# Two attention layers with routed experts on one core: counting of chosen experts and epsilon on POOL, PE's products and DVE's reads in another order

## The chip, the cores and the metric

One core of one Trainium2 chip. The metric is the device time of one execution in microseconds. Of the kernel before, three runs were timed; one further execution was profiled.

## The reference

Sixteen blocks of 128 tokens with 256 features run through two layers. Each layer is a cross attention and an expert network, both added to the residual stream `x`:

```python
x = x + xattn0(layernorm(x), ctx, ctx)          # 16 heads of 16, softmax over 128 keys
x = x + ffn0(layernorm(x))                      # 8 of 32 experts, and a shared one
x = x + xattn1(layernorm(x), ctx, ctx, mask)
x = x + ffn1(layernorm(x))                      # 2 of 8 experts
```

The router of layer 0 takes a sigmoid of 32 logits, adds a bias, scores eight groups of four by the sum of their best two, keeps four groups, picks the best eight experts in them and weighs them by their sigmoids, normalised. The shared expert is `(silu(h @ sg) * (h @ su)) @ sd`. The router of layer 1 takes a softmax of eight logits and keeps the best two. Each layer norm is `(x - mean) / sqrt(var + 1e-5)`.

## The kernel before

The kernel runs four stages, one behind the other: attention and routing of layer 0, the experts of layer 0, attention and routing of layer 1, the experts of layer 1. Only the two attention stages are touched by the change. What an attention stage hands on is a list per expert in HBM: each token's normed row, written by POOL's indirect transfers ("scatters") to the place that the token has among those that chose the same expert.

A tile is 128 tokens, so there are 16. Each of the engines PE, DVE, ACT, POOL and SP has its own `attention(l)` with a `body(i, ...)` that is one step. Step `i` does the scores and softmax of tile `i`, the first norm, keys and queries of tiles `i + 1` to `i + 3`, the output product and second norm of tile `i - 1`, the transposes of the normed rows of tile `i - 2`, the router of tile `i - 3`, and ranks, places and scatters of tile `i - 4`. `on[k]` says whether tile `i + k` exists. Steps 4 to 11 run as a loop of two rounds of four steps, the others are written out. The order of each engine's work in a step is that of its `body`, and engines wait for one another by semaphores; nothing else orders them.

The parts that the change and the prediction speak of:

- **POOL.** `power` (L413) takes the power -0.5 of the variance plus epsilon, `vare`, in one column, into `rstd`, for three norms: number 0 is the norm ahead of the attention, 1 the one behind it, 2 (layer 1 alone) the one of the experts. `index` (L418) copies the positions `pos` that DVE gives into `gpos` and drains; `scatter` (L423) waits for the positions and issues one transfer per chosen expert, eight in layer 0 and two in layer 1. Line 454 adds the output bias to `x`. Lines 446 to 449 apply gamma and beta in layer 1, with a drain between. A `drain` lets the next instruction start only when the ones before it are through.
- **DVE.** `maxima` (L753) takes the negated maximum of four heads per group; in layer 1 the mask is applied first, so a group takes two instructions (L758, L760), in layer 0 one. `places_read` (L720) reads the ranks and the logits that PE put into bank `VO`, `norm` (L655) applies a norm, `variance` (L649) makes mean and variance, with the addition of epsilon on line 653. `route0` (L674) and `route1` (L708) are the routers. `slots_of` (L728) counts, for each chosen expert of a token, how many chosen ones stand at or behind it: a copy, five shifted adds and a last addition. `places` (L736) calls it and makes the positions (L745), after a wait until the scatters of the tile before have landed. Each small instruction is followed by a drain.
- **PE.** `scores` (L966), `values` (L958, probabilities by values, one of four groups), `turn_probs` (L978, transposes of the probabilities), the router and rank products (L1002 to L1007), the shared product of layer 0 (L1014, L1070), the `combine` of layer 1 (L942, eight matmuls in two halves that add up the expert outputs of a token), the value product (L1028) and output product (L1049) into bank `VO`, query and key products (L1059, L1078) into bank `QK`, and the transposes of the normed rows (L1085, L1088).
- **ACT.** Exponentials (`exps`), copies of the turned probabilities (`probs_back`), of the values, and of the transposed rows (`both`), and the bias and scale of keys (L526) and queries (L565).
- **SP.** Loads of context, expert weights and slots, each behind the product that frees its buffer (L298, L301).

Of the kernel before, what the change touches and what calls it, by code (L numbers as in the profile page):

```python
# [18 lines left out]
ALU = mybir.AluOpType  # L19
# [3 lines left out]
P = 128  # L23
# [64 lines left out]
def build(nc, a, out):  # L88
    ctx = ExitStack()
    with ctx:  # L90
# [83 lines left out]
        vare = sb("vare", [P, 3])  # L174
        rstd = sb("rstd", [P, 3])
# [221 lines left out]
        def _(pool):  # L397
# [3 lines left out]
            pool.memset(vv[:, :, DK:VW], 1.0).then_inc(sem("consts"), 1)  # L401
            pool.memset(gsc[:], -BIG).then_inc(sem("consts"), 1)
# [20 lines left out]
            def scatter(l, t, rows, part):  # L423
                if part == 0:
                    pool.wait_ge(sem(f"pos{l}"), t + 1)
                    index(gpos[:, 0:TOPN[l]], pos[:, 0:TOPN[l]])
                for k in range(part * TOPN[l] // 2, (part + 1) * TOPN[l] // 2):
                    pool.indirect_dma_start(out=lists[l], out_offset=bass.IndirectOffsetOnAxis(ap=gpos[:, k:k + 1], axis=0),  # L428
                                            in_=rows[:, 0:ROWS[l]], in_offset=None).then_inc(sem(f"scat{l}"), 16)

            def attention(l):
                pool.wait_ge(sem("bo"), l + 1)
                if l == 1:
                    pool.wait_ge(sem("w1_in"), W1_IN)

                def body(i, half, quad, on):
                    rows = hrows[quad]
                    if on[2]:
                        power(l, 0, i + 2)
                    if l == 0:  # L440
                        if on[-4]:
                            scatter(0, i - 4, rows, 0)
                    elif on[-2]:
                        t, turned = i - 2, hrows[(quad - 2) % 4]
                        pool.wait_ge(sem("hn"), t + 1)
                        pool.tensor_copy(turned[:, D:D + 1], con[:, bass.ds(t + C_TOK, 1)])
                        pool.tensor_tensor(turned[:, 0:D], turned[:, 0:D], gamma[:], ALU.mult)
                        pool.drain()
                        pool.tensor_tensor(turned[:, 0:D], turned[:, 0:D], beta[:], ALU.add).then_inc(sem("hb1"), 1)
# [5 lines left out]
                    if l == 1 and on[-4]:  # L455
                        scatter(1, i - 4, rows, 0)
                        scatter(1, i - 4, rows, 1)
                    if on[-1]:
# [804 lines left out]
```

## Time and profile before

| | us |
|---|---|
| three timed runs | 1324.95, 1327.46, 1331.28 |
| median of them | 1327.46 |
| the profiled execution | 1326.12 |
| its span, first to last instruction | 1324.3 |
| PE busy in it | 1074.3 |
| DVE busy | 622.9 |
| POOL busy | 486.0 |
| ACT busy | 468.1 |

In it the attention of layer 0 takes from about 13 to 362 us, its experts to 660, the attention of layer 1 to 1031, its experts the rest. PEld is PE's loading of weights. Views of the trace: the windows give for a stretch its length, each engine's busy time with the number of instructions, the clock that was granted to PE as a share of full speed, and the share and rate of the DMAs. The timeline gives start, duration, engine, line, operation, output and inputs, the count of merged instructions, and in brackets how long the engine stood idle before it and what ended that. "issue" is time in which it waited for nothing that the trace shows. The groups give count, total busy time, mean nanoseconds of one, and the idle time before them. The chain of waits follows back, from the last instruction, what released each.

### The profile page before, as it was taken

How to read it: one execution, taken by the hardware profiler on the slowest of the kernel's cores; microseconds unless marked ns; L12 is line 12 of the kernel's file. 1: busy time of each engine (PE TensorE's matmuls, PEld its weight loads, DVE VectorE, ACT ScalarE, POOL GpSimd, SP SyncE). 2: the span in 40 equal slices, each digit the busy share in tenths (PEclk: the TensorE clock that was granted, in tenths of full speed). 3: DMA queues.
4: the chain of work that ended last, by engine and by line, in shares of the span. 5: the costliest groups of instructions: out<-in, count | busy, mean ns of one | idle time of the engine just before them, and what ended most of it. 6: DMA issues, size and time to landing. Idle time of an engine off the chain costs nothing.

```text
span 1324.3 us, 25861 instructions
## 1 busy us (share of the span) xinstructions
PE 1074.3 (81%) x6792; PEld 913.1 (69%) x6793; DVE 622.9 (47%) x2325; ACT 468.1 (35%) x1251; POOL 486.0 (37%) x675
## 2 busy tenths in 40 slices
PE   4898788875259999999768888788775599999995
PEld 3777577763147777777657777677664599999995
DVE  2367667764425565665535556465664111111111
ACT  2665555540022222222226545445541122222221
POOL 2115555555515555555501233233324122222221
PEclk9999999996579999999989989889875699999998
DMA  6323443432554444444453323232211566666666
GB/s 231 105 79 135 139 139 125 142 110 82 178 165 157 156 151 156 155 152 158 149 191 116 100 97 129 77 127 87 82 37 38 158 181 181 181 185 182 184 179 187
DMA packets 98224, 184.17 MB, mean 139 GB/s; under 512 B 15696, under 2 KB 61648, under 8 KB 95696
## 3 DMA queue, kind: packets, MB, share of 16 engines
q1 hardware_dynamic: 75504, 131.30, 32.4%
q0 software_dynamic: 19776, 48.98, 11.7%
q10 hardware_dynamic: 2880, 3.17, 0.7%
q8 instruction: 24, 0.39, 0.1%
q14 instruction: 40, 0.33, 0.1%
HBM read 124.66 MB, written 60.83 MB: 140 GB/s over the span
## 4 chain that ended last, share of the span: by engine, by line
PE 33%; issue 33%; POOL 17%; DVE 5%; ACT 4%; DVEq 2%; DMA 2%; ACTq 1%; POOLq 1%; SPq 1%
PE ps L939 15%; POOL lists L428 8%; PE ps L933 5%; POOL acc L486 4%; PE ps L1147 4%; PE ps L947 3%; DVE negmax L760 3%; PE ps L963 3%; POOL slots L476 2%; PE ps L981 2%; ACT probs L506 2%; DVEq L636 2%; PE ps L974 2%; POOL rstd L416 1%; ACTq L264 1%
## 5 line engine op out<-in xcount | busy, mean ns | idle before, releaser
L428 POOL DMA_INDIRECT lists<-hrows,gpos x160 | 157.2, 983 | 73.5 <-issue 73.5
L963 PEld LDWEIGHTS ps<-vv,probsT 128*128 128x128 f32 x1024 | 132.5, 199 | 42.4 <-ACT probsT L498 30.1
L963 PE MATMUL ps<-vv,probsT 128*128 128x17 f32 x1024 | 135.0, 265 | 22.9 <-ACT probsT L498 22.9
L939 PE MATMUL ps<-arena 128*128 (+1 forms) x588 | 143.1, 387 | 12.7 <-DMA arena<-in_wsd 12.7
L476 POOL DMA_INDIRECT slots<-probsT,ids x144 | 140.1, 973 | 33.6 <-issue 33.2
L939 PEld LDWEIGHTS ps<-asT,arena 128*128 128x128 f32 x1184 | 145.8, 194 | 6.9 <-issue 1.9
L939 PE MATMUL ps<-asT,arena 128*128 128x128 f32 x1184 | 146.5, 278 | 2.6 <-DMA arena<-in_w 2.6
L1173 PE MATMUL ps<-arena,probsT 128*128 x576 | 136.2, 379 | 0.0
L939 PEld LDWEIGHTS ps<-arena 128*128 128x128 f32 x588 | 107.2, 192 | 24.8 <-issue 12.3
L981 PE MATMUL ps<-con,probs 128*128 128x128 f32 x512 | 85.2, 292 | 39.6 <-ACT probs L506 39.0
L416 POOL TENSOR_TENSOR rstd<-vare,con 128x1 f32<-128x1 f32 x80 | 44.6, 558 | 185.7 <-DVE vare L653 185.5
L1173 PEld LDWEIGHTS ps<-arena,probsT 128*128 128x128 f32 x576 | 103.9, 190 | 11.1
L981 PEld LDWEIGHTS ps<-con,probs 128*128 128x128 f32 x512 | 63.8, 150 | 60.5 <-ACT probs L506 46.5
L907 DVE TENSOR_SCALAR qT<-ps,now 128x256 f32<-128x256 f32 x36 | 17.4, 484 | 181.0 <-PE ps L1173 181.0
L615 ACT ACTIVATE probsT<-ps 128x512 f32<-128x512 f32 x74 | 44.2, 597 | 160.2 <-PE ps L1173 154.8
L933 PE MATMUL ps<-con,arena 128*128 128x128 f32 x372 | 62.0, 282 | 40.6 <-DMA arena<-lists 26.2
L498 ACT ACTIVATE arena<-ps 128x512 f32<-128x512 f32 x74 | 44.2, 597 | 126.7 <-PE ps L933 126.6
L506 ACT ACTIVATE probs<-probs,negmax 128x128 f32<-128x128 f32 x256 | 81.3, 390 | 21.1 <-DVE negmax L760 19.9
L933 PEld LDWEIGHTS ps<-con,arena 128*128 128x128 f32 x372 | 44.3, 143 | 59.5 <-issue 55.3
L485 POOL TENSOR_TENSOR scrap<-zeros 128x1 f32<-128x1 f32 x36 | 6.6, 183 | 213.6 <-DVE ids L908 213.6
L947 PE MATMUL ps<-arena,con 128*128 128x256 f32 x256 | 72.7, 437 | 13.1 <-DMA arena<-slots 10.3
L506 ACT ACTIVATE probs<-ps,negmax 128x128 f32<-128x128 f32 x256 | 71.7, 389 | 30.1 <-DVE negmax L760 30.1
(208 smaller groups left out, 1827.4 us busy)
## 6 DMA issues: line engine op xcount, KB each, us to landing
arena<-in_w SPq DMA_DIRECT2D x152, 256.0 KB, 2.9
arena<-lists SPq DMA_DIRECT2D x152, 160.0 KB, 2.5
arena<-slots SPq DMA_DIRECT2D x16, 1024.0 KB, 6.3
arena<-in_we SPq DMA_DIRECT2D x16, 768.0 KB, 5.1
arena<-in_w SPq DMA_DIRECT2D x16, 512.0 KB, 4.2
arena<-lists SPq DMA_DIRECT2D x39, 134.0 KB, 2.1
ctxk<-in_ctx SPq DMA_DIRECT2D x32, 128.0 KB, 2.2
ctxv<-in_ctx SPq DMA_DIRECT2D x32, 128.0 KB, 2.4
```

The source lines that it names most:

```text
L416: pool.tensor_tensor(rstd[:, k:k + 1], vare[:, k:k + 1], con[:, C_HALF:C_HALF + 1], ALU.pow).then_inc(sem(f"rstd{l}_{k}"), 1)
L428: pool.indirect_dma_start(out=lists[l], out_offset=bass.IndirectOffsetOnAxis(ap=gpos[:, k:k + 1], axis=0), in_=rows[:, 0:ROWS[l]], in_offs ...
L476: pool.indirect_dma_start(out=slots, out_offset=bass.IndirectOffsetOnAxis(ap=ids0[:, 2 * j + k:2 * j + k + 1], axis=0), in_=yo0[j][:, k * ...
L486: pool.indirect_dma_start(out=acc1, out_offset=bass.IndirectOffsetOnAxis(ap=ids1[:, 0:1], axis=0), in_=yo1, in_offset=None, compute_op=ALU ...
L506: x = act.activation(probs[:, hd, :], src, ACT.Exp, bias=negmax[:, hd:hd + 1])
L933: mm = pe.transpose(dst[:, c * P:(c + 1) * P], src[:, c * P:(c + 1) * P], ident)
L939: mm = pe.matmul(dst, lhs(c), rhs(c), start=c == 0, stop=c == KC - 1)
L947: mm = pe.matmul(QK[:, 0:D], ident, gat0[odd][:, k, :], start=k == 0, stop=k == TOP0 - 1)
L963: mm = pe.matmul(AV[:, hd * VW:(hd + 1) * VW], probsT[:, g % 2, n, :], vv[:, hd, :], start=True, stop=True)
L981: mm = pe.transpose(SC[g][:, n * P:(n + 1) * P], probs[:, g * HG + n, :], ident)
L1147: mm = pe.matmul(ps[6 + j][:, k * D:(k + 1) * D], act0T[j][:, k * P:(k + 1) * P], arena[:, bass.ds(at[k] + KC * 2 * I0, D)], start=True, s ...
L1173: mm = pe.matmul(ps[6][:, 0:D], act1T[:, f * P:(f + 1) * P], arena[:, bass.ds(at + W2AT + f * D, D)], start=f == 0, stop=f == FC - 1)
```

## The change

On POOL, `power` adds epsilon itself, from a new column `epsc`, drains, and then takes the power; DVE's addition on line 653 goes. `power` of norm 0 runs one tile further ahead, and late in the step where it was first. In layer 0 the scatters are cut into two, four and two, with a `power` between the groups; before, four and four. `slots_of` moves from DVE to POOL, in front of the scatters, behind a wait for the tile's picks and a one-column addition. On DVE, `places` of layer 0 moves ahead of the shared product, `route0` is cut in two with the shared expert's addition to `x` between, and two of its instructions are fused into one. In layer 1 the ranks are read behind two of the four groups of maxima. On PE the last values of the tile before move behind router, shared product and the first half of the combine; the third group of values moves behind the shared product, and the key product behind the transposes of the normed rows. ACT's copy of those transposes moves ahead of the keys, one group of exponentials behind the tanh, and one copy of turned probabilities ahead of the queries.

The diff, cut to its core:

```diff
             def power(l, k, t):
                 pool.wait_ge(sem(f"var{l}_{k}"), t + 1)
+                pool.tensor_tensor(vare[:, k:k + 1], stat2[:, k, 1:2], epsc[:], ALU.add)
+                pool.drain()
                 pool.tensor_tensor(rstd[:, k:k + 1], vare[:, k:k + 1], con[:, C_HALF:C_HALF + 1], ALU.pow).then_inc(sem(f"rstd{l}_{k}"), 1)
...
+            def slots_of(t, rows):
+                pool.tensor_copy(above[0][:, 0:E0], picks[0][:, bass.ds(t * E0, E0)])
+                pool.drain()
+                for n in range(5):
+                    pool.tensor_tensor(above[1 - n % 2][:, 0:E0], above[n % 2][:, 0:E0], above[n % 2][:, 1 << n:E0 + (1 << n)], ALU.add)
+                    pool.drain()
+                slot = rows[:, D:].rearrange("p (e n) -> p e n", n=2)[:, :, 1]
+                pool.tensor_tensor(slot, above[1][:, 0:E0], con[:, bass.ds(t + C_SLOT, 1)].to_broadcast([P, E0]), ALU.add)
...
+                power(l, 0, 0)
                 def body(i, half, quad, on):
                     rows = hrows[quad]
-                    if on[2]:
-                        power(l, 0, i + 2)
...
+                    if l == 0:
+                        if on[-4]:
+                            pool.wait_ge(sem("picks0"), i - 3)
+                            pool.tensor_tensor(scrap[:, 3:4], zeros[:, 0:1], zeros[:, 0:1], ALU.add)
+                            slots_of(i - 4, rows)
+                            scatter(0, i - 4, rows, 0, 2)
+                        if on[-1]:
+                            power(0, 1, i - 1)
+                        if on[-4]:
+                            scatter(0, i - 4, rows, 2, 6)
+                        if on[3]:
+                            power(0, 0, i + 3)
+                        if on[-4]:
+                            scatter(0, i - 4, rows, 6, 8)
...
@@ ACT @@
+                    if on[1] or on[-3]:
+                        act.wait_ge(sem(f"eT_mm{l}"), i + 2)
...
+                        both(xhT, on[1], on[-3]).then_inc(sem(f"eT_c{l}"), 1)
                     if on[1]:
                         act.wait_ge(sem(f"k_mm{l}"), i + 2)
...
                     if on[0]:
                         exps(i, 0)
-                        exps(i, 1)
                     if l == 0 and on[-3]:
...
                     if on[0]:
+                        exps(i, 1)
                         probs_back(i, 0)
...
                         exps(i, 3)
+                        probs_back(i, 2)
...
                     if on[0]:
-                        probs_back(i, 2)
                         probs_back(i, 3)
@@ DVE @@
                 link(dve.bn_stats(stat[:, k, 0:6], src))
-                link(dve.bn_aggr(stat2[:, k, :], stat[:, k, 0:6]))
-                dve.tensor_scalar(vare[:, k:k + 1], stat2[:, k, 1:2], EPS, None, ALU.add).then_inc(sem(f"var{l}_{k}"), 1)
+                dve.bn_aggr(stat2[:, k, :], stat[:, k, 0:6]).then_inc(sem(f"var{l}_{k}"), 1)
...
-                link(dve.tensor_scalar(gsc[:, 1, 0:GRP], gsc[:, 1, 0:GRP], BIG, None, ALU.is_equal))
-                link(mul(e1.rearrange("p (g n) -> p g n", n=GSZ), scg,
-                         gsc[:, 1, 0:GRP].unsqueeze(2).to_broadcast([P, GRP, GSZ])))
+                link(dve.scalar_tensor_tensor(e1.rearrange("p (g n) -> p g n", n=GSZ),
+                                              gsc[:, 1, 0:GRP].unsqueeze(2).to_broadcast([P, GRP, GSZ]), BIG, scg,
+                                              ALU.is_equal, ALU.mult))
...
-                if l == 0:
-                    slots_of(t, rows)
...
-                        for g in range(NG):
+                        for g in range(NG if l == 0 else 2):
                             maxima(i, g)
                     if on[-3] or on[-4]:
                         places_read(l, i - 3, on[-4], on[-3])
                         if l == 1 and on[-3]:
                             route1_max()
+                    if on[0] and l == 1:
+                        for g in range(2, NG):
+                            maxima(i, g)
...
                         norm(l, 0, i + 2, xr(i + 2), xn[:]).then_inc(sem(f"xn{l}"), 1)
+                    if on[-4]:
+                        places(l, i - 4)
                     if on[-3] and l == 0:
...
-                    if on[-4]:
-                        places(l, i - 4, hrows[quad])
...
-                    if on[-3]:
-                        (route0, route1)[l](i - 3, hrows[(quad - 3) % 4])
+                    if on[-3] and l == 0:
+                        route0(i - 3)
+                    if on[-3] and l == 1:
+                        route1(i - 3, hrows[(quad - 3) % 4])
...
                         add(xr(i - 4), xr(i - 4), VO[:, 0:D]).then_inc(sem("shared"), 1)
+                    if on[-3] and l == 0:
+                        route0_picks(i - 3, hrows[(quad - 3) % 4])
@@ PE @@
                         scores()
-                    if on[-1]:
-                        values(i - 1, 3)
                     if on[1] or on[-3]:
                         pe.wait_ge(sem(f"eT_c{l}"), i + 2)
...
                         combine(comb_half, 1 - odd, 0)
+                    if on[-1]:
+                        values(i - 1, 3)
...
                         turn_probs(3)
-                        values(i, 2)
...
                         product(VO[:, 0:D], lambda c: sactT[:, c, :], lambda c: wsd[:, c, :]).then_inc(sem("sd_mm"), 1)
-                    if on[2]:
...
+                    if on[0]:
+                        values(i, 2)
...
                         last.then_inc(sem(f"eT_mm{l}"), 1)
+                    if on[2]:
...
+                        mm.then_inc(sem(f"k_mm{l}"), 1)
```

## Rows read from the trace of the kernel before

**Rows 1.** Windows: layer 0 from tiles 0, 8, 12; layer 1, tiles 3 to 15.

```profile
93.38:238.26 144.88, 123.14 (x890) 100.54 (x890) 101.43 (x416) 81.57 (x248) 79.09 (x96) 0.98 0.39 131
238.26:305.47 67.21, 53.71 (x356) 42.34 (x354) 45.27 (x192) 31.85 (x95) 36.91 (x44) 0.92 0.36 122
305.47:349.46 43.99, 18.68 (x49) 10.49 (x50) 22.00 (x114) 2.77 (x9) 24.38 (x29) 0.58 0.25 90
735.24:982.34 247.10, 198.36 (x1349) 171.95 (x1349) 144.76 (x466) 124.29 (x360) 77.87 (x126) 0.90 0.30 98
```

**Rows 2.** Chain of waits from 194 to 235 us, shares by engine and line.

```profile
by line: issue 53.6%; POOL lists L428 44.0%; POOL rstd L416 6.7%; POOL x_res L454 3.6%; POOLq L421 1.2%; POOLq L454 0.2%; POOLq L253 0.1%
```

**Rows 3.** Timeline of POOL, one step of layer 0.

```profile
202.94 0.20 POOL L420 TENSOR_TENSOR gpos<-pos,zeros 128x8 uint32<-128x8 uint32 x1 [4.33 <-DVE pos L745]
204.60 1.04 POOL L428 DMA_INDIRECT lists<-hrows,gpos  x1 [1.46 <-issue]
205.94 0.96 POOL L428 DMA_INDIRECT lists<-hrows,gpos  x1 [0.30 <-issue]
...
209.46 0.74 POOL L454 TENSOR_TENSOR x_res<-x_res,brow 128x256 f32 x1
...
210.91 1.04 POOL L428 DMA_INDIRECT lists<-hrows,gpos  x1 [0.20 <-issue]
...
215.75 0.58 POOL L416 TENSOR_TENSOR rstd<-vare,con 128x1 f32<-128x1 f32 x1
220.47 0.20 POOL L420 TENSOR_TENSOR gpos<-pos,zeros 128x8 uint32<-128x8 uint32 x1 [4.14 <-DVE pos L745]
```

**Rows 4.** Timeline of DVE, the same step.

```profile
198.64 0.41 DVE L657 TENSOR_SCALAR xn<-x_res,stat,rstd 128x256 f32 x1 [1.52 <-POOL rstd L416]
...
200.24 1.26 DVE L644 TENSOR_TENSOR above<-above 128x32 f32<-128x32 f32 x5
...
202.69 0.17 DVE L745 TENSOR_SCALAR pos<-top 128x8 uint32<-128x8 f32 x1 [0.15 <-issue]
...
209.43 0.81 DVE L701 TENSOR_SCALAR hrows<-comb,wsum 128x32 f32<-128x32 f32 x1 [0.43 <-issue]
```

**Rows 5.** Timeline of PE, one step of layer 1.

```profile
861.59 1.15 PE L974 MATMUL ps<-arena,tanh 32*128 32x256 f32 x16
...
864.08 1.97 PE L947 MATMUL ps<-arena,con 128*128 128x256 f32 x8
...
868.56 1.60 PE L939 MATMUL ps<-wat,ctxv 128*128 128x256 f32 x4 [2.08 <-DVE posm L644]
...
869.96 3.12 PE L947 MATMUL ps<-arena,con 128*128 128x256 f32 x8
...
879.88 1.07 PE L963 MATMUL ps<-vv,probsT 128*128 128x17 f32 x8 [0.76 <-ACT probsT L498]
...
882.29 1.15 PE L974 MATMUL ps<-kT,qT 32*128 32x256 f32 x16
```

**Rows 6.** Timeline of DVE, the same step.

```profile
868.25 0.17 DVE L644 TENSOR_TENSOR posm<-ps,con 128x16 f32<-128x16 f32 x1
...
869.26 0.42 DVE L647 TENSOR_TENSOR attn<-ps,rden 128x256 f32<-128x256 f32 x1
...
882.63 0.15 DVE L653 TENSOR_SCALAR vare<-stat 128x1 f32<-128x1 f32 x1
```

**Rows 7.** Windows in that step, the gap and the stretch behind it.

```profile
866.50:868.50 2.00, 0.00 (x0) 0.00 (x0) 1.84 (x4) 0.91 (x3) 0.00 (x0) 1.00 0.96 394
868.50:872.70 4.20, 4.14 (x12) 3.38 (x12) 1.64 (x6) 0.57 (x2) 2.21 (x4) 0.59 0.06 23
```

**Rows 8.** Groups by line: POOL's one-column addition.

```profile
L474 POOL TENSOR_TENSOR scrap<-zeros 128x1 f32<-128x1 f32 x72 | 13.6, 188 | 112.0 <-DVE ids L887 112.0
```

**Rows 9.** Timeline of POOL, layer 1: behind a drain, an addition and a scatter.

```profile
871.37 0.72 POOL L449 TENSOR_TENSOR hrows<-hrows,beta 128x256 f32<-128x256 f32 x1 [0.32 <-issue]
...
875.61 1.06 POOL L428 DMA_INDIRECT lists<-hrows,gpos  x1 [0.80 <-issue]
```

More of the change, by code:

```diff
@@ L174, in build @@
         vare = sb("vare", [P, 3])
+        epsc = sb("epsc", [P, 1])
         rstd = sb("rstd", [P, 3])
@@ L421, in index, with scatter @@
                 pool.drain()
-            def scatter(l, t, rows, part):
-                if part == 0:
+            def scatter(l, t, rows, first, end):
+                if first == 0:
                     pool.wait_ge(sem(f"pos{l}"), t + 1)
                     index(gpos[:, 0:TOPN[l]], pos[:, 0:TOPN[l]])
-                for k in range(part * TOPN[l] // 2, (part + 1) * TOPN[l] // 2):
+                for k in range(first, end):
                     pool.indirect_dma_start(out=lists[l], out_offset=bass.IndirectOffsetOnAxis(ap=gpos[:, k:k + 1], axis=0),
                                             in_=rows[:, 0:ROWS[l]], in_offset=None).then_inc(sem(f"scat{l}"), 16)
+            def slots_of(t, rows):
[6 more added lines that the diff above has]
+                pool.tensor_tensor(slot, above[1][:, 0:E0], con[:, bass.ds(t + C_SLOT, 1)].to_broadcast([P, E0]), ALU.add)
             def attention(l):
@@ L434, in attention @@
                     pool.wait_ge(sem("w1_in"), W1_IN)
+                power(l, 0, 0)
                 def body(i, half, quad, on):
                     rows = hrows[quad]
-                    if on[2]:
-                        power(l, 0, i + 2)
-                    if l == 0:
-                        if on[-4]:
[L442 to L449, printed above, removed]
                     if on[1]:
@@ L672, in output_bias, with route0 @@
                 add(brow[:, l, :], brow[:, l, :], VO[:, 0:D]).then_inc(sem("bo"), 1)
-            def route0(t, rows):
-                e1, s, sc, rep = (rsc[:, n, :] for n in range(4))
-                picks_t = picks[0][:, bass.ds(t * E0, E0)]
+            def route0(t):
+                e1, s, sc = (rsc[:, n, :] for n in range(3))
                 dve.wait_ge(sem("rexp0"), t + 1)
@@ L726, in places_read, with places @@
                 done(add(posm[:, a:b, 0:en], RB[:, a:b, 0:en], plus[:, a:b, 0:en]), f"ranked{l}")
-            def slots_of(t, rows):
-                link(dve.tensor_copy(above[0][:, 0:E0], picks[0][:, bass.ds(t * E0, E0)]))
-                for n in range(5):
-                    link(add(above[1 - n % 2][:, 0:E0], above[n % 2][:, 0:E0], above[n % 2][:, 1 << n:E0 + (1 << n)]))
-                slot = rows[:, D:].rearrange("p (e n) -> p e n", n=2)[:, :, 1]
-                link(dve.tensor_scalar(slot, above[1][:, 0:E0], con[:, bass.ds(t + C_SLOT, 1)], None, ALU.add))
-            def places(l, t, rows):
+            def places(l, t):
                 en, topn = EN[l], TOPN[l]
                 picks_t = picks[l][:, bass.ds(t * en, en)]
-                if l == 0:
-                    slots_of(t, rows)
                 add(picked[l][:], picked[l][:], picks_t)
@@ L1089, in body @@
                         last.then_inc(sem(f"eT_mm{l}"), 1)
+                    if on[2]:
+                        pe.wait_ge(sem(f"ctxk_in{l}"), (i + 3) * 16)
+                        if on[1]:
+                            pe.wait_ge(sem(f"q_c{l}"), i + 2)
+                        elif l == 1:
+                            pe.wait_ge(sem("comb"), i + 4)
+                        for m in range(KC):
+                            mm = product(QK[:, m * P:(m + 1) * P], lambda c: wk[:, c, m * P:(m + 1) * P], lambda c: ctxk[:, c, :])
+                        mm.then_inc(sem(f"k_mm{l}"), 1)
                 if l == 1:
```

49 lines of the change are left out of this document (24 added, 25 removed).

## The prediction

> **What bounds the kernel now.** I looked first at the windows that cut the two attention stages at fixed points [rows 1]. Over eight layer-0 tiles of 18.1 us each, PE is busy 15.4 us per tile, DVE 12.7, ACT 10.2 and POOL 9.9; over twelve layer-1 tiles of 20.6 us each it is PE 16.5, DVE 12.1, ACT 10.4, POOL 6.5. No engine fills its step, so waits set both. The expert stages hold none of the changed code; I leave them as they are.
>
> Layer 0: the chain of waits over two steps [rows 2] runs along POOL: its eight scatters and "issue", which here also holds the time it waits for DVE. POOL's own timeline closes the loop [rows 3]: it copies the positions into its index at 202.94, issues four transfers, adds the bias, takes a reciprocal root, issues four more, and only then takes the root (215.75) that DVE needs for its next norm. DVE stands 1.52 us idle for that root [rows 4], goes on at 198.64 through the norm, the shared-expert product and the counting, and gives the positions at 202.69. So POOL stands 4.33 us while DVE works, and DVE while POOL works: 202.94 to 220.47 is 17.53 us a tile. (Eight tiles at 17.53 leave 4.6 of the 144.88 us over: pauses in the loop that I keep.)
>
> Layer 1: PE is at the front of the path. It starts the value product at 868.56 after 2.08 us idle [rows 5], because the ranks lie in the same bank and DVE reads them (868.25) only behind all four pairs of maxima, which began when the scores ended at 862.74 [rows 5, 6]: 5.5 us, 1.37 a pair. PE then also runs slower. In the idle stretch the granted clock is 1.00, in the 4.2 us behind it 0.59, which is mostly the 1.2 GHz level of the two [rows 7]. The second half of the combine's eight matmuls takes 3.12 us there and the first, ahead of the gap, 1.97 [rows 5]. A third wait, 0.76 us, is for ACT's copy of the turned probabilities at 879.88.
>
> **The change in layer 0.** From DVE go the counting (five adds of 1.26 us [rows 4], a copy and a last add), one router operation and the epsilon additions, and the positions come ahead of the shared product. Between norm and positions lie 3.6 us now; about 0.8 stays. The root for the norm is now taken a step ahead, so the loop above is cut. POOL takes on what DVE gives up, and the question is POOL's own sum. Its prices: a one-column add is 0.19 us [rows 8], a 256-column one 0.72 [rows 9]; a straight line between gives 0.25 for 32 columns. A drain leaves 0.32 us between two operations when two transfers had been issued since the last drain [rows 9]; ahead of a transfer it leaves 0.80 with none issued [rows 9] and 1.46 with eight [rows 3]. So I take 0.08 us for each transfer and 0.16 for the drain alone.
>
> One step of POOL: bias 0.74, the dummy add 0.19; counting, seven operations at 0.25 and six drains at 0.16, with 0.16 for two transfers, 2.87; index 0.20 + 0.80 = 1.00; eight transfers in groups of two, four and two, the first of a group 1.04, the others 0.96 behind 0.30, and 0.20 ahead of the later groups, 9.82; two roots, each with an add and a drain, 2 x (0.19 + 0.16 + 0.57) + 6 x 0.08 = 2.32. Together **16.9 us**, against 17.53. POOL would then hardly wait: the positions need the last scatter landed, while POOL spends 3.8 us on bias and counting. PE's 15.4 busy is the floor below; POOL rules.
>
> Sum: the first positions come about 4 us earlier (the 2.8 us, and part of the 0.76 us wait in the steps before). Eight tiles gain 0.6 each, 4.8. The next four took 16.8 each and go to about 16.2 (no root for a later tile any more, PE near), 2.4. In the last three, 14.7 each now, POOL has nothing else to do, so the counting is exposed: 0.19 + 2.87 + 0.48 for the drain behind eight transfers + 1.00 + 9.86 = 14.4; nothing. Layer 0: **-11 us**.
>
> Bounds. The drain: from nothing (POOL's step 15.6) to 0.80 each, the larger gap there (22.0); I take 0.16, since it stands between two ordinary operations. Of the other edits: the router and shared product right behind the scores wait for ACT's copy of the turns, so those turns go ahead of the key product and ACT makes the copy ahead of the keys; the key product and the scores cover it. The context load that SP queues behind the key product starts one pair of turns later and has a step to land. Scatters stay eight and two per tile. ACT's keys come 0.6 us later; behind that wait only the shared product or the combine on PE, already held by 0.5 us of router. The last value product of the tile before, now behind the router, is awaited by DVE's normalisation, which still has its maxima to do. POOL's wait for the picks can't hold anything, as they precede a root that POOL has taken the step before.
>
> The Trainium skill, "GPSIMD Engine Reference", section "Engine selection", speaks against moving elementwise adds here: VectorE is to do them, being about twice as fast. At 256 columns the rows show 0.72 [rows 9] against 0.42 [rows 6], 1.7 times, and so agree. By its factor an add with its drain would take 0.5 us, POOL's step 17.4 and the whole 6 us more, 1273.
>
> **The change in layer 1.** The ranks are read behind two pairs of maxima, about 2.9 us after the scores, against 5.5. Between scores and ranks PE does router, half the combine, the last values and a turn, now as then: it stood ready at 866.48, 3.7 us after the scores [rows 5]. So the 2.08 us idle goes. What is late next: two pairs of maxima now lie between the ranks and DVE's normalisation of the attention, which PE turns. Up to there DVE does the same work in another order and is done at 869.68, 6.9 us after the scores [rows 6]. PE needs 3.7, the value product of 1.0 and half a combine of 1.97 at full clock, 6.7, with another turn more: I take no wait (bounds: nothing, and two pairs, 2.7). The 0.76 us wait goes, as ACT copies that group ahead of the queries and PE takes it later. At the end of the step DVE is ready at 882.78 and the next scores end at 883.44 [rows 5, 6]; PE loses the 0.76 there and DVE three additions, so DVE stays just ahead. Per tile 2.08 + 0.76 = 2.84 us, in thirteen tiles 37.
>
> Clock: the products at 0.59 cost 3.12 - 1.97 = 1.15 us for the combine half and, at the same ratio, 0.6 for the value product: 1.7 a tile, over some ten tiles 17. Bounds nothing and 17; I take 11, because some slow stretches may stay or move. The longer root (add and drain, 0.35 us, less DVE's dropped addition) has DVE's routing beside it. Layer 1: **-48 us**, a step near 17.
>
> The profiled execution took 1326.1 us, 1.3 below the median of the three runs. 1326.1 - 11 - 48 = **1267 us**.
>
> **Rivals.**
> - *POOL and DVE hold each other up*, 18%. At 209.43 a 32-column operation of DVE took 0.81 us, where its adds of that size take 0.25 [rows 4], and it ended with POOL's bias addition [rows 3]. If each of POOL's six added adds waits for one DVE add of 0.25, POOL's step is 18.4, layer 0 comes out some 6 us slower (eight tiles by 0.9, the others by less, the earlier start taking off 4), and the time is 1326 + 6 - 48 = 1284. Against it: DVE mostly waits for the landing while POOL counts. The Trainium skill, "SBUF — State Buffer", section "Who interferes with whom", has the rule: DVE and GpSimd share a port pair as an exclusive lock. The row agrees, with POOL as the winner.
> - *The wait moves within layer 1*, 10%. The maxima put behind the ranks make PE wait 2 us at the attention turn instead. 0.76 a tile stays, 10 in all, and no clock: 1326 - 11 - 10 = 1305.
> - *It doesn't do what it says*, 5%: ranks arrive late as before since the router waits for ACT, and POOL's sum is 17.5: 1326.
> - *Slower*, 7%: one mechanism, the drain on POOL. At 0.80 each, the eight added drains (six counting, two roots) make the step 22.0, 4.5 above now: twelve tiles 54, the last three 11, the earlier start takes off 4; with layer 1's -48 that is 1339. It decides from 0.7 us per drain. For it: 0.80 is a gap in the rows; against: that gap stands ahead of a transfer.
>
> **How the numbers follow.** My forecast has 60%, its own range 1252 to 1284 (layer 0 from -20, where only PE's floor is left, to -5; layer 1 from -54 to -37). The range of 1250 to 1308 takes in the first two rivals as well. About 0.5%, 6.6 us, is what a measurement tells from no change here: faster 0.88, same 0.05, slower 0.07.
>
> **What would show it.** Right: POOL's line of positions no longer waits for DVE, its step near 16.9 us and gaps of 0.16 between the counting adds; no DVE wait for the root; in layer 1 no PE wait for the ranks, granted clock near 1 behind the first turn, step near 17. Wrong: counting gaps of 0.3 or more, POOL steps above 17.5, or a new PE wait of 2 us at the attention turn.

## The result, and the profile after

| | before | after |
|---|---|---|
| median of 17 runs each | 1330.96 | 1320.8 |
| lowest to highest | 1323.02 to 1340.46 | 1308.55 to 1330.58 |
| the profiled execution | 1326.12 | 1320.02 |
| first layer-0 index copy on POOL | 93.38 | 95.58 |
| last layer-0 index copy | 349.46 | 393.20 |
| first scatter of the layer-0 experts | 387.2 | 428.9 |
| last layer-1 index copy | 1027.5 | 1022.5 |

Times in us. One run of after, 1330.58, fell in a slow state and is left out of the ratio. The ratio after to before is 0.9922, with an interval of 0.99 to 0.9944: faster by 0.8%, where 1267 (4.5%) was forecast, and outside the range of 1250 to 1308. The table shows two large effects of opposite sign. At the first scatter of the layer-0 experts the new kernel is 41.7 us behind. At the last index copy of layer 1 it is 5.0 ahead. So layer 1 gained some 47, and layer 0 lost 42.

The windows after, cut at the same tiles as [rows 1] (length, busy time of PE, PEld, DVE, ACT and POOL, granted clock, DMA share and rate):

```profile
95.58:266.04 170.46, 131.40 (x906) 113.74 (x907) 86.99 (x342) 86.65 (x259) 98.16 (x177) 0.91 0.33 112
266.04:345.80 79.76, 59.47 (x360) 48.43 (x360) 37.16 (x158) 31.70 (x94) 44.42 (x81) 0.82 0.30 103
345.80:393.20 47.40, 18.90 (x53) 10.29 (x52) 17.11 (x94) 2.77 (x9) 30.18 (x54) 0.57 0.23 84
774.23:980.13 205.90, 189.56 (x1349) 169.68 (x1348) 136.62 (x434) 125.08 (x359) 87.26 (x165) 0.91 0.36 117
```

Against [rows 1]: the eight layer-0 tiles take 25.6 us more, the next four 12.6, the last three 3.4; the twelve layer-1 tiles take 41.2 less. In layer 0 POOL is busy 98.16 of 170.46 us. So it isn't short of time for its work: it stands still for the rest.

**Layer 0: where POOL stands.** POOL's timeline of one step after, from one bias addition to the next. Line 432 is now the scatter, 418 the addition of epsilon, 420 the root, 437 to 443 the counting, 424 the index:

```profile
222.03 0.74 POOL L457 TENSOR_TENSOR x_res<-x_res,brow 128x256 f32 x1
...
222.84 0.22 POOL L437 CAST above<-picks 128x32 f32 x1
223.76 0.24 POOL L440 TENSOR_TENSOR above<-above 128x32 f32<-128x32 f32 x1 [0.70 <-issue]
224.15 0.24 POOL L440 TENSOR_TENSOR above<-above 128x32 f32<-128x32 f32 x1 [0.15 <-issue]
...
225.79 0.24 POOL L443 TENSOR_TENSOR hrows<-above,con 128x32 f32<-128x32 f32 x1 [0.22 <-issue]
225.99 0.20 POOL L424 TENSOR_TENSOR gpos<-pos,zeros 128x8 uint32<-128x8 uint32 x1
226.99 1.00 POOL L432 DMA_INDIRECT lists<-hrows,gpos  x1 [0.79 <-issue]
228.29 0.97 POOL L432 DMA_INDIRECT lists<-hrows,gpos  x1 [0.30 <-issue]
229.29 0.20 POOL L418 TENSOR_TENSOR vare<-stat,epsc 128x1 f32<-128x1 f32 x1
231.00 0.61 POOL L420 TENSOR_TENSOR rstd<-vare,con 128x1 f32<-128x1 f32 x1 [1.52 <-issue]
231.81 1.04 POOL L432 DMA_INDIRECT lists<-hrows,gpos  x1 [0.19 <-issue]
...
235.69 0.96 POOL L432 DMA_INDIRECT lists<-hrows,gpos  x1 [0.30 <-issue]
236.68 0.30 POOL L418 TENSOR_TENSOR vare<-stat,epsc 128x1 f32<-128x1 f32 x1
238.76 0.57 POOL L420 TENSOR_TENSOR rstd<-vare,con 128x1 f32<-128x1 f32 x1 [1.78 <-issue]
239.52 1.16 POOL L432 DMA_INDIRECT lists<-hrows,gpos  x1 [0.20 <-issue]
240.99 0.96 POOL L432 DMA_INDIRECT lists<-hrows,gpos  x1 [0.30 <-issue]
241.96 0.74 POOL L457 TENSOR_TENSOR x_res<-x_res,brow 128x256 f32 x1
```

Eight added drains stand in this step, and their gaps are not alike. The drains between the counting adds leave 0.15 us, as forecast, and the last of them 0.22. The first of the counting leaves 0.70; ahead of it the last two scatters have just been issued. The root behind two scatters waits 1.52, the one behind four 1.78. In other steps both are longer, up to 3.58 behind two and 4.34 behind four. The waits of 126 to 292 us (who waits for whom: us in total, times, the longest):

```profile
POOL rstd L420 <- issue: 36.6, 15, 4.3
...
DVE xn L679 <- POOL rstd L420: 23.1, 7, 7.1
DVE pos L762 <- DMA lists<-hrows,gpos: 22.7, 8, 3.3
```

"issue" says that the trace shows no releaser for the root. What releases it can be read from another engine. DVE writes the positions of the next tile only when the scatters of the tile before have landed. Its timeline, one step apart:

```profile
223.57 0.17 DVE L762 TENSOR_SCALAR pos<-top 128x8 uint32<-128x8 f32 x1 [3.27 <-DMA lists<-hrows,gpos]
...
243.49 0.17 DVE L762 TENSOR_SCALAR pos<-top 128x8 uint32<-128x8 f32 x1 [3.27 <-DMA lists<-hrows,gpos]
```

DVE is let go by the landing and writes at 223.57; POOL's first counting add, behind its drain, begins at 223.76, 0.19 us later. In the next step DVE writes at 243.49, and that add begins at 243.68, again 0.19 later. So POOL's drain and DVE's semaphore seem to wait for the same event.

The landings themselves stand in the trace, as events of the scatters' semaphore. Behind the two scatters the last one comes at 230.79, and the record of POOL's drain ends at 230.91; behind the four it is 238.46 and 238.66. So it is all through layer 0: the 22 drains of the roots that have scatters ahead of them end 0.12 to 0.21 us behind the last landing, the first drains of the counting 0.12 to 0.37. The experiments below test what this wait costs.

**Layer 1: as forecast.** PE's timeline of one step after, which answers to [rows 5]:

```profile
790.17 1.15 PE L998 MATMUL ps<-kT,qT 32*128 32x256 f32 x16
...
795.05 1.03 PE L963 MATMUL ps<-wat,ctxv 128*128 128x256 f32 x4
795.91 1.89 PE L971 MATMUL ps<-arena,con 128*128 128x256 f32 x8
...
800.35 0.66 PE L1005 MATMUL ps<-con,probs 128*128 128x128 f32 x4 [0.91 <-ACT probs L529]
...
803.92 0.96 PE L987 MATMUL ps<-vv,probsT 128*128 128x17 f32 x8
...
806.19 1.15 PE L998 MATMUL ps<-arena,tanh 32*128 32x256 f32 x16
```

The value product no longer waits for the ranks. The second half of the combine takes 1.89 us instead of 3.12, and the last values don't wait for ACT's copy. Scores to scores take 16.02 us instead of 20.70. The windows from scores to scores (length, PE busy, granted clock, DMA share and rate), first of before, then of after:

```profile
776.64:797.34 20.70, 17.03 (x117) 0.92 0.32 109
797.34:816.36 19.02, 15.34 (x117) 1.00 0.35 120
```

```profile
790.17:806.19 16.02, 15.07 (x117) 1.00 0.42 141
838.75:856.90 18.15, 16.96 (x118) 0.91 0.37 124
872.92:892.41 19.49, 18.42 (x117) 0.82 0.35 115
```

Before, seven of the first ten steps took 20.7 us at 0.92 and two took 19.02 at 1.00, which is the 2.4 GHz level throughout. After, eight of ten take 15.9 to 16.4 at 1.00; the other two are the lines shown. So the idle stretches that went are worth 19.02 - 16.02 = 3.0 us a step, and the clock 20.70 - 19.02 = 1.68.

### The profile page after: what moved, and what is told of

Read it like the earlier page. It is cut to its first block, busy times and chain, and to the rows that moved or that the text cites. A ratio compares the mean times of both kernels' runs of the same rounds, so it can differ in the third digit from the quotient of the medians.

```text
span 1318.2 us, 25846 instructions
## 1 busy us (share of the span) xinstructions
PE 1079.2 (82%) x6792; PEld 934.0 (71%) x6793; DVE 579.9 (44%) x2117; ACT 472.8 (36%) x1251; POOL 532.9 (40%) x884
## 4 chain that ended last, share of the span: by engine, by line
issue 39%; PE 23%; POOL 19%; POOLq 7%; DVE 4%; DVEq 3%; DMA 2%; ACT 1%; ACTq 1%; SPq 1%
PE ps L963 10%; POOL lists L432 7%; PE ps L957 4%; POOL acc L509 4%; PE ps L1172 4%; DVEq L659 3%; POOLq L419 2%; POOL slots L499 2%; POOL rstd L420 2%; POOLq L438 2%; DVE negmax L777 2%; POOLq L441 2%; PE ps L971 1%; PE ps L987 1%; PE ps L1005 1%
## 5 line engine op out<-in xcount | busy, mean ns | idle before, releaser
L987 PEld LDWEIGHTS ps<-vv,probsT 128*128 128x128 f32 x1024 | 144.2, 210 | 12.1 <-issue 8.0
L1005 PE MATMUL ps<-con,probs 128*128 128x128 f32 x512 | 91.4, 308 | 38.4 <-ACT probs L529 38.2
L1005 PEld LDWEIGHTS ps<-con,probs 128*128 128x128 f32 x512 | 68.6, 161 | 47.3 <-ACT probs L529 40.1
L638 ACT ACTIVATE probsT<-ps 128x512 f32<-128x512 f32 x74 | 44.2, 597 | 160.0 <-PE ps L1198 154.8
L521 ACT ACTIVATE probsT<-ps 128x512 f32<-128x512 f32 x128 | 77.7, 607 | 5.2 <-PE ps L1005 5.1
L418 POOL TENSOR_TENSOR vare<-stat,epsc 128x1 f32<-128x1 f32 x80 | 15.8, 197 | 155.8 <-DVE stat L675 155.1
```

What stands on the lines that cost most here:

```text
L521: return act.activation(dst, src, ACT.Copy)
L638: act.activation(act1T[:, k * 512:(k + 1) * 512], ps[2 + k][:], ACT.Silu).then_inc(sem(f"silu1_{k}"), 1)
L987: mm = pe.matmul(AV[:, hd * VW:(hd + 1) * VW], probsT[:, g % 2, n, :], vv[:, hd, :], start=True, stop=True)
L1005: mm = pe.transpose(SC[g][:, n * P:(n + 1) * P], probs[:, g * HG + n, :], ident)
```

## The experiments

Three theories of the loss in layer 0. **First**: a drain on POOL behind scatters holds until those in flight have landed. **Second**: the operations that POOL took over are dear in themselves, beside DVE's. **Third**: the new place of DVE's positions, ahead of the shared product, costs the time. The gains in layer 1 were taken apart as well.

**Epsilon back on DVE.** The root has no drain ahead of it:

```diff
-                pool.tensor_tensor(vare[:, k:k + 1], stat2[:, k, 1:2], epsc[:], ALU.add)
-                pool.drain()
...
-                dve.bn_aggr(stat2[:, k, :], stat[:, k, 0:6]).then_inc(sem(f"var{l}_{k}"), 1)
+                link(dve.bn_aggr(stat2[:, k, :], stat[:, k, 0:6]))
+                dve.tensor_scalar(vare[:, k:k + 1], stat2[:, k, 1:2], EPS, None, ALU.add).then_inc(sem(f"var{l}_{k}"), 1)
```

> The changed kernel with the addition of epsilon back on DVE, so that no root on POOL has a drain ahead of it. Theory 1 (a drain on POOL holds until every scatter already issued has landed; the drains of the two roots cost layer 0 some 4.5 us a tile): the layer-0 step falls from 20.5 us to about 16, where POOL's sum (15.9) and PE meet; the whole comes to about 1265 us, 0.95 of the kernel before. Theory 2 (POOL's counting itself and the shared port with DVE are what is dear): only the two additions go, 0.4 us a tile, ratio about 0.987. Theory 3 (the positions, which wait for the landing ahead of the shared product, hold DVE and through it PE): no change beyond that either, ratio about 0.987. Layer 1 stays at steps of 16.2 us in all.

Measured: 1276.7 us, ratio 0.9606 (0.9561 to 0.965). The last layer-0 index copy comes at 345.33, where it was 393.20. Removing the addition and its drain gives the loss back. Which of the two it was, the next kernel tells.

**The drain alone exchanged.** The addition stays on POOL, and the root waits for the addition's own semaphore:

```diff
-                pool.tensor_tensor(vare[:, k:k + 1], stat2[:, k, 1:2], epsc[:], ALU.add)
-                pool.drain()
+                pool.tensor_tensor(vare[:, k:k + 1], stat2[:, k, 1:2], epsc[:], ALU.add).then_inc(sem(f"eps{l}_{k}"), 1)
+                pool.wait_ge(sem(f"eps{l}_{k}"), t + 1)
```

> The changed kernel with epsilon still added on POOL, but the root waits on a semaphore of that addition in place of the drain. Theory 1: the addition's own completion does not depend on scatters, so the step is nearly that of the run with epsilon on DVE, about 0.3 us a tile more: layer-0 step 16 to 16.5, total about 1268 us, ratio 0.953. If it is the added work on POOL and not the drain: as the changed kernel, ratio 0.99.

Measured: 1264.88 us, ratio 0.9516 (0.9476 to 0.9557). POOL's timeline of a step of this kernel:

```profile
122.98 0.20 POOL L424 TENSOR_TENSOR gpos<-pos,zeros 128x8 uint32<-128x8 uint32 x1
...
126.28 0.20 POOL L418 TENSOR_TENSOR vare<-stat,epsc 128x1 f32<-128x1 f32 x1
126.56 0.57 POOL L420 TENSOR_TENSOR rstd<-vare,con 128x1 f32<-128x1 f32 x1
127.32 1.04 POOL L432 DMA_INDIRECT lists<-hrows,gpos  x1 [0.20 <-issue]
...
132.19 0.20 POOL L418 TENSOR_TENSOR vare<-stat,epsc 128x1 f32<-128x1 f32 x1
132.47 0.57 POOL L420 TENSOR_TENSOR rstd<-vare,con 128x1 f32<-128x1 f32 x1
...
137.66 1.79 POOL L440 TENSOR_TENSOR above<-above 128x32 f32<-128x32 f32 x5 [0.94 <-issue]
...
139.87 0.20 POOL L424 TENSOR_TENSOR gpos<-pos,zeros 128x8 uint32<-128x8 uint32 x1
```

Root follows addition by 0.28 us from start to start, with two and with four scatters just issued. Index to index takes 16.89 us. The same operations at the same places, ordered by another means: the second theory falls for the epsilon additions. The drain that is left behind scatters, the first of the counting, still costs 0.94. Not all steps are as short as this one: from tile 0 to tile 8 the kernel takes 142.30 us (86.61 to 228.91), 17.8 a tile.

**One drain into the kernel before.** It stands in layer 0 behind the first four scatters and the bias addition, where nothing needs it:

```diff
+                    if l == 0 and on[-4]:
+                        pool.drain()
                     if l == 1 and on[-4]:
                         scatter(1, i - 4, rows, 0)
```

> The kernel before with one more drain on POOL, behind the first four scatters of a layer-0 tile, and nothing else. Theory 1: the drain holds POOL until the fourth scatter has landed, 2.6 us behind its start, so 1.6 to 1.7 us more on a path that POOL and DVE share: layer-0 step 17.5 to 19.2, sixteen tiles, total about 25 us longer, ratio 1.019. The price of the prediction (0.16 us and 0.08 per scatter, of which the later drain gets 0.32 back): 0.2 us a tile, 3 us in all, ratio 1.002.

Measured: 1358.74 us, ratio 1.0222 (1.0164 to 1.0281). POOL's timeline behind the fourth scatter of one step:

```profile
202.52 0.96 POOL L428 DMA_INDIRECT lists<-hrows,gpos  x1 [0.31 <-issue]
203.51 0.74 POOL L454 TENSOR_TENSOR x_res<-x_res,brow 128x256 f32 x1
208.83 0.57 POOL L416 TENSOR_TENSOR rstd<-vare,con 128x1 f32<-128x1 f32 x1 [4.59 <-issue]
```

The prediction's price for this drain, 0.16 + 4 x 0.08 = 0.48 us, is short by a factor of more than nine in this step: the root waits 4.59 us behind the bias addition. In before it followed at once. From index to index this step takes 21.99 us (197.31 to 219.30), against 17.53 [rows 3]. The last layer-0 index copy comes at 380.12, 30.7 us later than in before. So one drain makes a loss of the same kind in the kernel before.

The wait isn't as long in every step. The same drain behind four scatters, some steps later:

```profile
287.37 0.96 POOL L428 DMA_INDIRECT lists<-hrows,gpos  x1 [0.31 <-issue]
290.15 0.57 POOL L416 TENSOR_TENSOR rstd<-vare,con 128x1 f32<-128x1 f32 x1 [1.07 <-issue]
```

What differs is what else the DMA engines move. Between 200 and 209 us the queue of SP's loads moves 1.05 MB beside the scatters; between 284 and 290.2 us it moves nothing (queue: packets, MB, share of 16 engines):

```profile
q1 hardware_dynamic: 432, 1.05, 39.7%
```

In the first of these steps the packets of the third and fourth scatter, issued at 201.25 and 202.52, begin only at 204.56, and the last lands at 208.53. In the second, the packets of the fourth, issued at 287.37, begin at 288.90 and have landed by 289.86. So a drain behind the same four scatters holds 1.07 or 4.59 us, as their landing is late or not. That the loads make it late is read from these traces; no kernel here moves the loads elsewhere.

**Positions behind the shared product again**, as in before, in layer 0 alone:

```diff
-                    if on[-4]:
+                    if on[-4] and l == 1:
                         places(l, i - 4)
...
+                    if on[-4] and l == 0:
+                        places(l, i - 4)
                     if on[3] and l == 1:
                         combine(i + 3)
```

> The changed kernel with DVE's positions of layer 0 back behind the shared product. Theory 3 (the shared product behind a wait for the landing holds PE's queries, 3.9 us a tile of PE wait in the trace): PE's wait goes, layer-0 step falls by 2 to 4 us, ratio about 0.96. Theory 1 (POOL with its drains is the bound, and the others merely wait for it): the step stays at 20.5 us or within 0.5 of it, ratio 0.985 to 1.0.

Measured: 1319.25 us, ratio 0.9899 (0.9862 to 0.9937); the interval overlaps that of after, so nothing changed that can be told. The third theory falls.

**Layer 1, ranks behind all four pairs of maxima**, as in before:

```diff
-                        for g in range(NG if l == 0 else 2):
+                        for g in range(NG):
                             maxima(i, g)
...
-                    if on[0] and l == 1:
-                        for g in range(2, NG):
-                            maxima(i, g)
```

> The changed kernel with the ranks of layer 1 read behind all four pairs of maxima again. If that read gave layer 1 its gain: PE waits about 2 us for the ranks again and runs the products behind the wait at the lower clock, so the layer-1 step goes from 16.2 us back to 18.5 to 20, thirteen tiles, total 30 to 50 us above the changed kernel (ratio to the kernel before 1.01 to 1.03). If the order of PE's and ACT's work gave it: within 10 us of the changed kernel (ratio below 1.0).

Measured: 1337.46 us, ratio 1.0044 (1.0016 to 1.0073). From the waits of its twelve layer-1 tiles, and two of its windows from scores to scores:

```profile
PE ps L960 <- DVE posm L667: 24.2, 12, 2.3
```

```profile
805.96:825.58 19.62, 16.81 (x117) 0.91 0.34 115
845.21:863.14 17.93, 15.13 (x117) 1.00 0.38 125
```

The wait for the ranks is back, 2.0 us a tile, and with it the slow clock in six of the first ten steps. The twelve tiles take 228.87 us, 23.0 more than after. The pair of lines separates the two prices: 17.93 - 16.02 = 1.9 us for the wait, 19.62 - 17.93 = 1.7 for the clock that follows it. The whole kernel is only some 17 us slower than after, less than the 30 to 50 that were expected, because layer 0 of the profiled execution ended 6 us earlier (last index copy at 387.13). The other sixteen runs of after differ among themselves by as much (1308.55 to 1324.55).

**Layer 1, the third values and ACT's copy where they were** (both layers):

```diff
@@ ACT @@
-                        probs_back(i, 2)
                     if on[1]:
                         act.wait_ge(sem(f"q_mm{l}"), i + 2)
...
                     if on[0]:
+                        probs_back(i, 2)
                         probs_back(i, 3)
@@ PE @@
                         turn_probs(3)
+                        values(i, 2)
...
-                    if on[0]:
-                        values(i, 2)
```

> The changed kernel with the third group of values back behind the last turn and ACT's copy of that group back behind the queries. Layer 0 is held by POOL and stays at 20.5 us a tile. In layer 1 the wait of 0.76 us a tile comes back: step 16.2 to 17, about sixteen tiles, total 10 to 13 us above the changed kernel (ratio to the kernel before 1.0). If that wait was covered anyway: as the changed kernel, 0.992.

Measured: 1333.63 us, ratio 1.0014 (0.9972 to 1.0056). From the waits of its twelve layer-1 tiles, and a window from scores to scores:

```profile
PE ps L987 <- ACT probsT L521: 8.8, 12, 0.8
```

```profile
811.72:828.70 16.98, 15.36 (x118) 1.00 0.39 133
```

The wait of 0.73 us is back in each of the twelve tiles, and a step is 16.98 instead of 16.02, at the full clock. In the first ten steps of this kernel the granted clock is 1.00, so here the wait is paid once; in the kernel above it is paid again in most steps by the clock behind it. Over the twelve tiles this kernel takes 209.29 us, only 3.4 more than after, as two of after's first ten steps ran at a lower clock; over all sixteen tiles of layer 1 the two profiled executions end 9.4 us apart (last index copy at 1031.94 and 1022.51). So 0.96 is the price in a step at the full clock, and not a sum over the stage.

**The counting's drains exchanged as well.** On top of the second kernel, each operation of the counting waits for the semaphore of the one before:

```diff
-                pool.tensor_copy(above[0][:, 0:E0], picks[0][:, bass.ds(t * E0, E0)])
-                pool.drain()
+                pool.tensor_copy(above[0][:, 0:E0], picks[0][:, bass.ds(t * E0, E0)]).then_inc(sem("counted"), 1)
                 for n in range(5):
-                    pool.tensor_tensor(above[1 - n % 2][:, 0:E0], above[n % 2][:, 0:E0], above[n % 2][:, 1 << n:E0 + (1 << n)], ALU.add)
-                    pool.drain()
+                    pool.wait_ge(sem("counted"), t * 6 + n + 1)
+                    pool.tensor_tensor(above[1 - n % 2][:, 0:E0], above[n % 2][:, 0:E0], above[n % 2][:, 1 << n:E0 + (1 << n)], ALU.add).then_inc(sem("counted"), 1)
+                pool.wait_ge(sem("counted"), t * 6 + 6)
```

> The version with the root on a semaphore, and the six drains of the counting on POOL replaced by semaphores too. Theory 1: the first of those drains still waited for two scatters (0.7 us a tile, more at the end of the stage where eight are in flight) and the others cost 0.1 more than a semaphore: layer-0 step 16.9 to 16, the last three tiles 15 to 12.5, total about 15 us below that version, near 1250 us, ratio 0.94. If PE and ACT already set the step at 16.9: no change but for the last three tiles, ratio 0.946 to 0.952.

Measured: 1250.11 us, ratio 0.9416 (0.9387 to 0.9446), the fastest kernel of this study: 5.8% under before, 5.1% under after (0.9416 / 0.9922 = 0.949). POOL's timeline in one layer-0 step, and the window of another (length, busy time of PE, PEld, DVE, ACT and POOL, granted clock, DMA share and rate):

```profile
134.03 1.53 POOL L440 TENSOR_TENSOR above<-above 128x32 f32<-128x32 f32 x5
135.75 0.24 POOL L443 TENSOR_TENSOR hrows<-above,con 128x32 f32<-128x32 f32 x1 [0.18 <-POOL above L440]
```

```profile
174.24:190.50 16.26, 15.34 (x118) 13.36 (x118) 11.95 (x43) 11.41 (x37) 12.07 (x23) 1.00 0.42 145
```

Five adds take 1.53 us, and nothing holds the first of them, though the last scatter ahead of it, issued at 131.95, lands only at 134.67. The index's drain, which is left, now has eight transfers behind the last drain, and its gap is 1.45 us where it was 0.79: part of what the counting's drains cost has moved there. The step is 16.26 us with PE busy 15.34 of it at a clock of 1.00, so PE is near the floor that the prediction named. But POOL's rows of this step hold no wait for another engine, so its own sum is as long as the step; which of the two sets it isn't shown.

**The counting back on DVE**, on top of the second kernel (epsilon on POOL by semaphore):

```diff
-                            pool.wait_ge(sem("picks0"), i - 3)
-                            pool.tensor_tensor(scrap[:, 3:4], zeros[:, 0:1], zeros[:, 0:1], ALU.add)
-                            slots_of(i - 4, rows)
                             scatter(0, i - 4, rows, 0, 2)
...
-            def places(l, t):
+            def slots_of(t, rows):
...
+            def places(l, t, rows):
...
+                if l == 0:
+                    slots_of(t, rows)
```

> The version with the root on a semaphore, and the counting back on DVE, ahead of the wait for the landing. If POOL's sum is what sets layer 0 (16.9 us there): POOL loses 3.4 us a tile, the step falls to PE's and ACT's floor near 16 and the last three tiles go from 15 to about 13.3, total 12 to 20 us below that version, ratio 0.937 to 0.943, and the move of the counting to POOL was worth nothing by itself. If DVE's time is what counts: the step rises by up to 2 us, ratio 0.96 to 0.97.

Measured: 1257.86 us, ratio 0.9457 (0.9434 to 0.948). That lies between the second kernel (0.9516) and the one above (0.9416), its interval touches both, and neither of the two expectations fits. With drains the counting is no better on POOL than on DVE. With semaphores its move is worth 0.4% by the ratios; the four runs here (1256.01 to 1258.56) all lie above the four of the kernel above (1249.5 to 1255.45), but the intervals overlap, so a gain is likely and not shown.

**The order around the scores as before**, on top of the fastest kernel: key product ahead of the transposes, the last values ahead of the router, ACT's copy of the transposes behind the keys:

```diff
@@ ACT @@
-                    if on[1] or on[-3]:
-                        act.wait_ge(sem(f"eT_mm{l}"), i + 2)
...
                         x.then_inc(sem(f"k_c{l}"), 1)
+                    if on[1] or on[-3]:
+                        act.wait_ge(sem(f"eT_mm{l}"), i + 2)
...
@@ PE @@
                         scores()
+                    if on[-1]:
+                        values(i - 1, 3)
...
-                    if on[-1]:
-                        values(i - 1, 3)
...
+                    if on[2]:
+                        pe.wait_ge(sem(f"ctxk_in{l}"), (i + 3) * 16)
```

> The version with all semaphores (root and counting), and the order around the scores as before: last values of the tile before ahead of the router, key product ahead of the turns, ACT's keys ahead of its copy of the turns. If that order carries a part of layer 1's gain: a wait of 0.3 to 0.4 us a tile on PE ahead of the router comes back, layer-1 step 16.0 to 16.4, and in layer 0, now near PE's floor, the same: 8 to 12 us above that version, ratio 0.948 to 0.951. If the ranks between the maxima and the third group of values carry all of it: ratio 0.942, unchanged.

Measured: 1254.47 us, ratio 0.9429 (0.9392 to 0.9466), which can't be told from the fastest kernel. The router right behind the scores carries next to nothing of the gain.

## Why the prediction was wrong

The step that failed is the price of the drain in POOL's layer-0 sum: "0.08 us for each transfer and 0.16 for the drain alone", and with it the term "two roots ... 2.32". The one step of the timeline above, against the prediction's terms:

| term of POOL's step | forecast | measured | from the rows |
|---|---|---|---|
| bias and dummy addition | 0.93 | 0.81 | 222.03 to 222.84 |
| counting | 2.87 | 3.15 | 222.84 to 225.99 |
| index | 1.00 | 1.00 | 225.99 to 226.99 |
| eight transfers | 9.82 | 9.99 | 2.30 + 5.06 + 2.63 |
| two roots with addition and drain | 2.32 | 4.98 | 229.29 to 231.61, 236.68 to 239.33 |
| step | 16.9 | 19.9 | 222.03 to 241.96 |

All terms hold within 0.3 us but one. Over 126 to 292 us the waits of the roots come to 36.6 us in fifteen; at two a step that is 4.9 us, against 0.8 in the sum, and the mean step of the eight tiles is 170.46 / 8 = 21.3 us. The prediction read its price off gaps behind transfers that had long landed: the index of the kernel before is written when DVE gives the positions, and DVE gives those behind the last landing [rows 3], so its 1.46 us ahead of the first transfer held no landing. A drain behind transfers still in flight stood nowhere in layer 0 of before. The row nearest to it was the 0.80 end of the bounds, and even that was too low for the two roots.

- **What the price left out is the landing.** A drain holds until the transfers ahead of it have landed. The part that the prediction took, 0.08 us for each transfer since the last drain, holds beside it: the index's gap is 0.79 us with none and 1.45 with eight in the kernel with all semaphores.
- **POOL's work in layer 0, right; the forecast step is what the kernel does without the roots' drains.** The second kernel's 16.89 us answers to 16.9, in part by luck: two roots there cost 1.70 where 2.32 stood, and the counting 3.36 where 2.87 stood. Its total of 1264.88 against 1267 is luck in part too: in its profiled execution layer 0 ends 5.7 us before that of the kernel before (343.72 against 349.46), where 11 was forecast.
- **The loop through POOL and DVE, not cut.** The forecast let DVE's norm find its root waiting. With roots up to 4.3 us late, DVE waits for them again, 23.1 us in seven times.
- **First positions, missed.** They were to come 4 us earlier, and came 2.2 later. Over the kernels run here this first copy lies between 86.25 and 95.58 us without an order that follows from the edits; that stays open.
- **Layer 1, right: 47 us against 48.** The forecast put 2.84 a tile on the two waits and 1.7 on the clock; the windows give 3.0 and 1.68, and the two undone parts 1.9 and 0.96. The attention turn waits for DVE at most 1.0 us, in eight of the twelve tiles: the bound from nothing to 2.7 held, and the rival that moved the whole wait there (1305) didn't come. Of what the clock gives, two steps at 0.91 and 0.82 take 5.6 back: (18.15 - 16.02) + (19.49 - 16.02).
- **The rival on the other side, right in kind.** It named the drain on POOL, at 0.80 us each, as what could make the change slower. The mean over the eight drains of a step is about that, by coincidence: 0.70, four of 0.15, 0.22 and 4.9 for the roots give 6.4 / 8 = 0.80. But they are not alike. It forecast a loss in layer 0 of 61 us, and 42 came. A chance of 7% was low for a price that the prediction had itself bounded up to 0.80, and that only a gap behind landed transfers spoke against.
- **POOL and DVE holding each other up, not seen on POOL.** The counting adds take 0.24 us each beside DVE's work, what the straight line gave them. The Trainium skill, "SBUF — State Buffer", section "Who interferes with whom", lets the two engines lock each other out; nothing in POOL's rows here shows it.
- **The rule on moved additions.** A 32-column addition and its drain on POOL take 0.39 us from start to start, DVE's 0.25 [rows 4], a ratio of 1.56; with a semaphore 0.31. By the Trainium skill, "GPSIMD Engine Reference", section "Engine selection", it would be about two. The counting's additions were not what cost the time.

Open: what the landing would cost if SP's loads lay elsewhere in the step. Open too is why the kernel with epsilon on DVE is 12 us behind the one with the semaphore: its twelve layer-1 tiles take 205.56 us where the other's take 199.77.

## What to carry to other kernels

A drain is priced by what is still in flight on its engine's queue, and by what else the DMA engines move then, not by the operations beside it: before moving dependent work onto an engine that issues transfers, look where its drains fall against the landings, and order the two operations by their own semaphore where transfers are out. A gap read off a trace is a price only for a place in the same state; ask of the row what had already landed. And of a gain that is made of idle PE, count the clock of the stretch behind it too: here 2 us of idle cost 1.7 more in most steps.

## What the runs showed of the hardware

- POOL's drain takes in its own indirect transfers. In after it ended 0.12 to 0.37 us behind their last landing, and left 1.52 us behind two just issued, 1.78 to 4.34 behind four, and 0.15 between two additions with none out. It lets go within 0.2 us of the moment at which an engine that waits for the landing goes on.
- The landing of an indirect transfer is late when other queues move much: in the kernel with the one drain, the wait behind four was 1.07 us where SP's loads moved nothing and 4.59 where they moved 1.05 MB in 9 us.
- A semaphore from a POOL operation to the next one on POOL costs less than the bare drain: addition to root 0.28 us from start to start, five dependent 32-column adds 1.53 us, against 0.39 apiece with drains.
- PE's granted clock in a step with one idle stretch of 2.0 us was 0.91 in most cases and 1.00 in the others, in the same kernel and with the same order of work (19.62 and 17.93 us). In the steps with a 0.73 us stretch in its place it stayed at 1.00.
